# Second attention of a fused two-block kernel: the values become the stationary operand in 32-column tiles, and the score maxima run up to two tiles ahead

**Profile.** One profiled execution on the slowest core, in us unless ns is written; L12 is line 12 of the kernel. 1 busy time (PEld: TensorE's weight loads), 2 busy tenths in 40 slices (PEclk: granted clock), 3 DMA queues, 4 the chain that ended last, 5 costly groups with the idle time before them and its releaser, 6 DMA issues. The chain is left out here.

```text
span 371.5 us, 5571 instructions
## 1 busy us (share of the span) xinstructions
PE 301.5 (81%) x1762; PEld 221.1 (60%) x1770; DVE 257.8 (69%) x653; ACT 135.1 (36%) x239; POOL 107.4 (29%) x85
## 2 busy tenths in 40 slices
PE   0479899779999999999789997599888888665774
PEld 0234345568889888988655554167666666533454
DVE  5749998256568767679787779922564567589893
ACT  1147676141452354243224445732222213221221
POOL 8307999920322430101341114000011111113210
PEclk9999999599999999999999999956998889887885
DMA  5900000000000002000000000000000000000000
GB/s 173 270 29 1 0 0 0 2 0 0 2 3 0 0 0 58 0 0 3 1 0 2 0 2 2 0 0 2 0 3 0 2 0 2 1 0 0 14 14 28
DMA packets 9531, 5.68 MB, mean 15 GB/s; under 512 B 2181, under 2 KB 9000, under 8 KB 9512
## 3 DMA queue, kind: packets, MB, share of 16 engines
q1 hardware_dynamic: 8720, 4.30, 4.3%
q10 hardware_dynamic: 791, 1.14, 1.0%
HBM read 4.92 MB, written 0.52 MB: 15 GB/s over the span
## 5 line engine op out<-in xcount | busy, mean ns | idle before, releaser
L1681 PE MATMUL outs<-big,pe_room 128*128 128x96 f32 x256 | 39.5, 311 | 4.8 <-ACT pe_room L687 4.8
L1681 PEld LDWEIGHTS outs<-big,pe_room 128*128 128x128 f32 x256 | 35.4, 218 | 10.1 <-ACT pe_room L687 6.9
L387 POOL TENSOR_TENSOR rn<-ssq,mhalf 128x24 f32 (+1 forms) x8 | 33.2, 4169 | 11.2 <-DVE ssq L818 11.2
L687 ACT ACTIVATE pe_room<-scores 128x1024 f32<-128x1024 f32 x16 | 16.3, 1027 | 54.1 <-PE scores L1651 54.1
L859 DVE TENSOR_REDUCE negmax<-ring 128x2 bf16<-128x512 f32 x32 | 22.1, 690 | 16.5 <-PE ring L1399 15.2
L1430 PE MATMUL outs<-big,pe_room 128*128 (+1 forms) x256 | 33.2, 275 | 0.0
L1430 PEld LDWEIGHTS outs<-big,pe_room 128*128 128x128 f32 x256 | 31.0, 191 | 0.5
L461 POOL TENSOR_TENSOR rstd<-vpe,mhalf 128x1 f32<-128x1 f32 x8 | 4.8, 599 | 90.5 <-DVE vpe L1137 90.5
L391 POOL TENSOR_TENSOR qkn<-big,rn 128x1536 f32<-128x1536 f32 x8 | 22.1, 2763 | 17.1 <-PE ring L1380 17.0
L563 ACT ACTIVATE halves<-ring 64x512 fp32r<-64x512 f32 x16 | 9.5, 591 | 41.0 <-PE ring L1380 40.9
L1416 PE MATMUL scores<-halves 128*128 128x256 f32 x64 | 24.0, 374 | 0.4 <-DVE mblk L866 0.4
(11 more groups left out here) (258 smaller groups left out, 750.2 us busy)
## 6 DMA issues: line engine op xcount, KB each, us to landing
cst<-in_consts ACTq DMA_DIRECT2D x1, 518.0 KB, 3.4
c_rows<-in_ctx SPq DMA_DIRECT2D x1, 512.0 KB, 6.4
qkn<-in_w SPq DMA_DIRECT2D x1, 512.0 KB, 7.5
x_rows<-in_x SPq DMA_DIRECT2D x1, 512.0 KB, 6.3
wkv_s<-in_wkv SPq DMA_DIRECT2D x1, 512.0 KB, 3.9
out_rows<-x_rows SPq DMA_DIRECT2D x8, 64.0 KB, 1.6
bc<-in_vecs ACTq DMA_DIRECT2D x1, 384.0 KB, 7.0
qkn<-in_qweights SPq DMA_DIRECT2D x1, 384.0 KB, 6.4
```

The lines of the kernel that those rows point to most:

```text
L387: nc.gpsimd.tensor_tensor(rn[:, t, :], ssq[:, t, :], mhalf[:, :], ALU.pow).then_inc(normed, 1)
L687: nc.scalar.activation(pe_room[:, c * H * P:(c + 1) * H * P], S[c][:, :], ACT.Exp)\
L1681: last = mm(O[t % 2][:, h * V1:h * V1 + VN], pe_room[:, (j // 2) * H * P + at:(j // 2) * H * P + at + P], v1[:, t, m, h * V1:h * V1 + VN], ...
```

**Timings so far.**

- device time, median of 3 (lowest to highest): 372.34 us (372.16 to 372.84)
- profiled execution: device time, span: 373.37 us, 371.5 us
- mean granted TensorE clock: 0.915
- PE, PEld busy: 301.5 us (81%), 221.1 us (60%)
- DVE, ACT, POOL busy: 257.8 us (69%), 135.1 us (36%), 107.4 us (29%)

**Reference program.**

```
s_a = einsum('bhtd,bhkd->bhtk', q_a, k_a)
s_t = einsum('bhtd,bhkd->bhtk', q_t, k_t) * ratio_g
w = softmax(concatenate([s_a, s_t], axis=-1) / sqrt(HD), axis=-1)
out = einsum('bhtk,bhkd->bhtd', w, concatenate([v_a, v_t], axis=2))
out = lin(out, W_o, b_o)
x = out + x
xn = (x - mean(x)) / sqrt(var(x) + EPS) * gamma + beta
x = relu(lin(xn, W_ffn, b_ffn))          # added to the block's input
```

**Modification.** In the mix of the second attention the values of one head (128 keys x 32 columns) are now the stationary operand and the probabilities (128 keys x 128 rows) are streamed. Four heads write to the four groups of 32 output partitions, in the order of all four heads for the first half of the keys and then all four for the second. The result has heads as partitions, so ScalarE copies it to SBUF and two transposes on TensorE put it back before the division. ScalarE instead of VectorE now copies the transposed maxima, and the choice of the head moves into eight matmuls with masks (headrow) instead of four with ones. The first two maxima of a tile are taken two tiles ahead. The bias of the last linear layer becomes a matmul with a row of ones, and the addition of the epsilon moves from VectorE to GpSimd; the copy of the mean is gone. Semaphores, waits and the code behind the last tile are adapted (left out below).

```diff
-        max_bank = lambda t, j: (O[t % 2] if j % 2 else R[0])[:, :]
+        max_bank = lambda j: (R[0], O[1])[j % 2][:, :]
+        mix_rows = O[0][:, 2 * P:4 * P].rearrange("p (h n) -> p h n", n=32)
...
+                pool.wait_ge(z_moments, count(t, 1, 2))
+                nc.gpsimd.tensor_scalar(vpe[:, t:t + 1], mv[:, t % 2, 1:2], EPS, None, ALU.add).then_inc(z_eps, 1)
+                pool.wait_ge(z_eps, count(t))
+                nc.gpsimd.tensor_tensor(rstd[:, t:t + 1], vpe[:, t:t + 1], mhalf[:, 0:1], ALU.pow).then_inc(z_powed, 1)
...
+            def max_rows(t):
+                act.wait_ge(C.maxT, count(t))
+                act.wait_ge(C.shifted, count(t - 2))
+                nc.scalar.activation(mblk[t % 2][:, 0, :], R[0][:, 0:P], ACT.Copy).then_inc(C.maxT_ready, 1)
+
+            def mixed_heads(t):
+                act.wait_ge(C.mixed, count(t, 1, 2))
+                act.wait_ge(C.rows_ps, count(t - 1))
+                nc.scalar.activation(mixT, O[0][:, 0:2 * P], ACT.Copy).then_inc(C.mixT_ready, 1)
...
+            max_rows(0)
             for t in range(B):
                 exponentials1(t, 0)
                 if t >= 2:
@@ -700,6 +722,9 @@
                 if t >= 1:
                     outT(C, t - 1, P)
                 exponentials1(t, 1)
+                if t + 1 < B:
+                    max_rows(t + 1)
+                mixed_heads(t)
...
-                                        max_bank(t, j).rearrange("p (e n) -> p e n", e=2), axis=AX.X, op=ALU.max,
+                                        max_bank(j).rearrange("p (e n) -> p e n", e=2), axis=AX.X, op=ALU.max,
                                         negate=True).then_inc(C.maxed, 1)
 
-            def max_operand1(t):
-                dve.wait_ge(C.maxT, count(t))
-                dve.wait_ge(C.shifted, count(t - 2))
-                nc.vector.tensor_tensor(mblk[t % 2][:, 0:2, :], R[1][:, 0:P].unsqueeze(1).broadcast_to([P, 2, P]),
-                                        tilemask[:, :].unsqueeze(2).broadcast_to([P, 2, P]),
-                                        ALU.mult).then_inc(C.mblk_ready, 1)
-
             def divide1(t):
-                heads = O[t % 2][:, 0:H * V1].rearrange("p (h n) -> p h n", n=V1)
-                dve.wait_ge(C.mixed, count(t, 1, 2))
-                nc.vector.reciprocal(rden[:, :], heads[:, :, DH1]).then_inc(C.rdend, 1)
+                dve.wait_ge(C.rows_ps, count(t))
+                nc.vector.reciprocal(rden[:, :], mix_rows[:, :, DH1]).then_inc(C.rdend, 1)
                 dve.wait_ge(C.rdend, count(t))
                 dve.wait_ge(C.oT_ps, count(t - 1))
                 nc.vector.tensor_tensor(
-                    o_rows[:, 0:D].rearrange("p (h d) -> p h d", d=DH1), heads[:, :, 0:DH1],
+                    o_rows[:, 0:D].rearrange("p (h d) -> p h d", d=DH1), mix_rows[:, :, 0:DH1],
                     rden[:, :].unsqueeze(2).broadcast_to([P, H, DH1]), ALU.mult).then_inc(C.divided, 1)
...
-            def x4_biased(t):
+            def x4_added(t):
                 dve.wait_ge(zff_ps, count(t))
-                nc.vector.tensor_tensor(z_rows[:, t, :], R[1][:, D:2 * D], bc[:, BC_BFFN, :], ALU.add)\
-                    .then_inc(x4_moments, 1)
-
-            def x4_added(t):
-                dve.wait_ge(x4_moments, count(t, 0, 5))
-                nc.vector.scalar_tensor_tensor(out=x_rows[:, t, :], in0=z_rows[:, t, :], scalar=0.0,
+                nc.vector.scalar_tensor_tensor(out=x_rows[:, t, :], in0=R[1][:, D:2 * D], scalar=0.0,
                                                in1=x_rows[:, t, :], op0=ALU.max, op1=ALU.add).then_inc(x4_moments, 1)
...
             def x4_mean(t, par):
-                nc.vector.bn_aggr(mv[:, 2 + par, :], stat[:, 2 + par, :]).then_inc(x4_moments, 1)
-
-            def x4_variance(t, par):
-                dve.wait_ge(x4_moments, count(t, 3, 5))
-                nc.vector.tensor_copy(means[:, bass.ds(t, 1)], mv[:, 2 + par, 0:1])
-                nc.vector.tensor_scalar(vpe[:, bass.ds(t + B, 1)], mv[:, 2 + par, 1:2], EPS, None, ALU.add)\
-                    .then_inc(x4_moments, 1)
+                dve.wait_ge(x4_moments, count(t, 1, 3))
+                nc.vector.bn_aggr(mv[:, B + t, :], stat[:, 2 + par, :]).then_inc(x4_moments, 1)
 
             def attend1_vecs(t):
...
-                maximum1(t + 1, 0)
-                maximum1(t + 1, 1)
+
+                if t + 1 < B:
+                    maximum1(t + 1, 2)
+                    maximum1(t + 1, 3)
                 if t >= 1:
                     save_z(t - 1)
                 if t >= 2:
-                    x4_biased(t - 2)
+                    x4_added(t - 2)
                 if t >= 1:
                     dve.wait_ge(C.y_ready, count(t - 1))
-                maximum1(t + 1, 2)
-                if t >= 1:
                     z_sums(t - 1, (t - 1) % 2)
                 if t >= 2:
-                    x4_added(t - 2)
-                    dve.wait_ge(x4_moments, count(t - 2, 1, 5))
+                    x4_sums(t - 2, t % 2)
                 if t >= 1:
-                    dve.wait_ge(z_moments, count(t - 1, 0, 3))
-                maximum1(t + 1, 3)
-                if t >= 1:
+                    dve.wait_ge(z_moments, count(t - 1, 0, 2))
                     z_mean(t - 1, (t - 1) % 2)
                 if t >= 2:
-                    x4_sums(t - 2, t % 2)
-                    dve.wait_ge(x4_moments, count(t - 2, 2, 5))
-                if t >= 1:
-                    z_variance(t - 1, (t - 1) % 2)
-                max_operand1(t + 1)
-                if t >= 2:
                     x4_mean(t - 2, t % 2)
-                    x4_variance(t - 2, t % 2)
+                if t + 2 < B:
+                    maximum1(t + 2, 0)
+                    maximum1(t + 2, 1)
+                divide1(t)
                 if t >= 1:
                     z_normalized(t - 1, (t - 1) % 2)
-                divide1(t)
...
+                    pe.wait_ge(C.maxT_ready, count(t - 1))
                 elif j == 1:
-                    pe.wait_ge(C.divided, count(t - 2))
+                    pe.wait_ge(C.maxed, count(t - 1, 3, 4))
                 else:
                     pe.wait_ge(C.maxed, count(t, j - 2, 4))
                 rows = slice(32 * j, 32 * j + 32)
-                dst = max_bank(t, j).rearrange("p (e m n) -> p e m n", e=2, m=2)
+                dst = max_bank(j).rearrange("p (e m n) -> p e m n", e=2, m=2)
                 for m in range(2):
...
                 pe.wait_ge(C.maxed, count(t, 3, 4))
-                mm(R[1][:, 0:P], negmax1[t % 2][:, :, :].rearrange("p j r -> p (j r)"), ident_bf[:, :], start=True,
+                mm(R[0][:, 0:P], negmax1[t % 2][:, :, :].rearrange("p j r -> p (j r)"), ident_bf[:, :], start=True,
                    stop=True).then_inc(C.maxT, 1)
...
-                pe.wait_ge(C.mblk_ready, count(t))
+                pe.wait_ge(C.maxT_ready, count(t))
                 pe.wait_ge(rope_sum, 8)
                 pe.wait_ge(C.expd, count(t - 1, 1, 2))
                 pairs = [(S[j // 2][:, (j % 2) * 512:(j % 2 + 1) * 512], slice(32 * j, 32 * j + 32)) for j in range(4)]
-                for bank, rows in pairs:
-                    mm(bank.rearrange("p (m c) -> p m c", m=2), ones_bf[rows, :],
-                       mblk[t % 2][rows, 0:2, :].rearrange("p e n -> p (e n)").unsqueeze(1).broadcast_to([32, 2, 2 * P]),
-                       start=True, stop=False)
+                for e in range(2):
+                    for bank, rows in pairs:
+                        mm(bank.rearrange("p (m e n) -> p e m n", m=2, e=2)[:, e, :, :], headrow[rows, e, :],
+                           mblk[t % 2][rows, 0, :].unsqueeze(1).broadcast_to([32, 2, P]), start=e == 0, stop=False)
...
-                mm(R[1][:, D:2 * D], zT[par], w1T[:, WF, :], start=True, stop=True).then_inc(zff_ps, 1)
+                mm(R[1][:, D:2 * D], ones_row[:, :], bc[0:1, BC_BFFN, :], start=True, stop=False)
+                mm(R[1][:, D:2 * D], zT[par], w1T[:, WF, :], start=False, stop=True).then_inc(zff_ps, 1)
...
-            def mix1(t, heads):
-
-
-                pe.wait_ge(C.expd, count(t, heads[0] // 4, 2))
-                for h in heads:
-                    j, e = h // 2, h % 2
-                    for m in range(2):
-                        at = (((j % 2) * 2 + m) * 2 + e) * P
-                        last = mm(O[t % 2][:, h * V1:h * V1 + VN],
-                                  pe_room[:, (j // 2) * H * P + at:(j // 2) * H * P + at + P],
-                                  v1[:, t, m, h * V1:h * V1 + VN], start=(m == 0), stop=(m == 1))
-                return last
+            def mix1(t, c):
+
+
+                pe.wait_ge(C.expd, count(t, c, 2))
+                if c == 0:
+                    pe.wait_ge(C.divided, count(t - 1))
+                for m in range(2):
+                    for h in range(4 * c, 4 * c + 4):
+                        j, e = h // 2, h % 2
+                        at = c * H * P + (((j % 2) * 2 + m) * 2 + e) * P
```

(118 more changed lines are left out.)

**Forecast.** TensorE was taken to set the pace where the change acts. Seven periods going from 9.9 to 6.7 us save 3.2 x 7 = 22 us, the end cancelling: 372.3 - 22 gives 350 us, range 342 to 361.

**Effect.** The edit saved 7.3% of the run time.

| | before | after |
|---|---|---|
| median (lowest to highest) | 372.59 us (370.66 to 381.39) | 345.57 us (342.38 to 347.95) |
| ratio, 95% interval | | 0.9275 (0.9240 to 0.9311) |
| span of the profiled execution | 371.5 us | 345.9 us |
| first to last first-half exponentials, seven periods | 69.1 us | 42.9 us |
| ahead of them | 244.4 us | 247.0 us |

A forecast was written before the change was run, and what follows sets the result against it.

The forecast's parts named there:

- four column groups overlap: In the mix on TensorE: if column groups overlap, half a mix costs about 0.5 us, saving 3 us a tile.
- The length of a tile's path at the high clock: Second attention: shifted scores, two exponentials, half a mix, copy and transposes of a tile come to 5 to 6 us.
- What was added on the path: Per tile: ScalarE copy of the mix, two transposes, extra mask and bias matmuls, estimated at 1.3 us.
- VectorE's work too would come to 5 to 6 us a tile: In the second attention, VectorE's own work, after losing about 1 us, was put at 5 to 6 us a tile.
- the prediction's own row: Profile of the kernel before, second attention: VectorE is busy only 4.9 of 10 us, TensorE 8.7.
- TensorE will wait more often, so I expect the low clock for a good part, and 6.7 us per tile: Seven periods of the second attention: more waits bring the low clock, 6.7 us per tile, saving 3.2 us each.
- a gain and a loss of about 1 us that cancel: Behind the last tile: VectorE saves about 1 us of small operations and gives it back in the longer last mix.
- The feared outcome: Column groups do not overlap, half a mix stays 2 us, each period gains 1.1 us: 380 us; chance of slower 0.05.

**Why the prediction was right.**

**Outcome.** Forecast were 350 us and a range of 342 to 361; measured were 345.6 us. The kernel became 27 us faster because a tile of the second attention went from 9.87 to 6.13 us on average, seven times. The main cause is the new mix, which takes 1.3 us of TensorE a tile instead of 4, together with an order of work, the first two maxima of a tile taken two tiles ahead, with which the granted clock stays at 1.00. Neither does it alone. With the old mix put back alone the kernel took 363.3 us, about 18 more than the changed one; with the two-ahead maxima taken out alone it took 371.0 us, about 25 more, almost the whole gain.

**The forecast that four column groups overlap was right, its size a little low.** About 0.5 us was forecast for half a mix and 0.65 measured. With the stationary values made 128 columns wide, so that nothing can overlap, half a mix took 2.05 us, a tile 8.26 us instead of 5.62, and the kernel 366.2 us. That run widens the weight loads too (1.86 us busy for half a mix in place of 0.38). That the groups overlap is seen from float32 matmuls without groups in the same kernel: 128 of their streamed columns take 0.107 us, by which the 16 instructions of half a mix would take about 1.7 us one after another (an estimate), and they take 0.65. The Trainium skill, page "TensorEngine Tiling (Array Packing)", section "When to Use Tiling", names this swap: exchange the stationary and the streamed operand where the streamed side has 32 columns, and use four column tiles. This trace agrees that it pays, by a factor of 3.1 (2.02 to 0.65).

**The length of a tile's path at the high clock was right, its parts in part by luck.** 5 to 6 us were forecast, from the scores, two exponentials, half a mix, the copy and the transposes; 5.62 were measured. In the chain of one tile stand one exponential (1.0 us) and both halves of the mix (1.3), and 1.1 us of the last linear layer's and the output projection's matmuls between them, which the forecast path left out. What was added on the path was sized well: 1.3 us forecast, and copy (0.40), transposes (0.44) and bias (0.41) make 1.25 us, and the eight mask matmuls hold the scores back no longer than the four before did (0.23 us). The forecast that VectorE's work too would come to 5 to 6 us a tile did not come true. It is busy 17.3 of 22 us in the stretch after the fourth tile's start, 4.4 us a tile, and is not in the chain; the prediction's own row (4.9 us busy in 10 us, less 1 us) would have given about 4.

**The failed step is "TensorE will wait more often, so I expect the low clock for a good part, and 6.7 us per tile".** The average is 6.13 us, and from the fourth tile to the end of the stage the clock is 1.00 without a break; only the first two periods (15 us) run at the low clock, where before it was the first (12 us). The step reasoned from shorter work to longer waits, and left out that the early maxima remove the long wait of a tile. In the kernel before, TensorE waited 0.8 to 1.0 us for the last maximum in each tile from the second on; after, its longest wait for VectorE in a steady tile is 0.4 us (a weight load's). This term is 0.6 us a tile, 4 of the 4.4 us by which the forecast was too high.

**The early maxima had no term of their own, and that was the gap in the reasoning.** What they shorten on the path is small: a tile without them takes 6.47 us at the high clock, 0.85 more than with them. What goes with them is large. Without them TensorE waits 0.79 us for the first maximum, the clock falls to 0.50 in the fourth tile and stays there, and a tile takes 10.4 us. Six useless matmuls put into that wait brought the clock back to 1.00, the tile to 6.47 us and the kernel from 371.0 to 350.4 us. So of the 25 us that the early maxima are worth beside the new mix, about 20 are the clock and 5 the path. That the wait by itself brings the low clock is not shown: with the old mix in the new order TensorE waited 0.88 us in each tile and the clock stayed at 1.00, and with that mix's streamed columns cut from 96 to 32 it was 0.50 in a tile in which TensorE did not wait.

**The clock's share in the kernel before was smaller.** Eight useless matmuls in its wait of 1.0 us brought three tiles from 10.4 to 8.8 us and the kernel to 369.6 us (ratio 0.991, interval 0.987 to 0.995). The seven periods took 69.1 us before, 57.8 with the old mix in the new order, and 42.9 after: 14.9 us are the new mix (2.4 us in a steady tile, 8.03 to 5.62) and 11.3 the rest of the change. Of these 11.3, 4.8 are the clock in three tiles, and most of the others a shorter tile at the same clock (8.83 to 8.03 in a steady one). The split holds for this order of steps only: all of the change without the early maxima was worth nearly nothing (371.0 us).

**Around the stage.** Forecast was a gain and a loss of about 1 us that cancel. In the two traces the part behind the start of the last exponentials is 2.0 us shorter, and the part ahead of the first 2.6 us longer. Of those 2.6, 2.0 are there already at 215 us, ahead of all work that the change touches: the clock between 60 and 110 us was 0.86 in one execution and 0.90 in the other. Of the other 0.6 us, 0.3 come with the copy of the first tile's maxima, which ScalarE starts later than VectorE did, and 0.3 between the masks and the end of the scores, where more matmuls stand. Why the part behind is shorter was not looked into. No run isolated the bias matmul or the epsilon on GpSimd.

**The feared outcome did not come.** 380 us was named for column groups that do not overlap and leave half a mix at 2 us. With half a mix at 2.05 us the kernel took 366.2 us, still below the time before: a tile took 8.26 us at a clock of 1.00, where the forecast had added 1.1 to the old 9.9 and taken nothing off for the new order and the clock. What could have made the change fruitless was something else: the new mix without the new order.

**What to carry to other kernels.**

When TensorE's work in a stage is shortened, price the stage at both clock levels: here a tile at the low one took 10.4 us and at the high one 6.47, more than the mix itself had saved. A float32 matmul with 128 stationary and at most 96 streamed columns was bound by its weight loads here; exchanging the two and using column groups took two thirds off the mix (4 us a tile to 1.3), and about half with the copy and the two transposes counted. To find out whether a wait costs by itself or by the clock, fill it with matmuls that compute nothing and look at the period again. That tells what the clock costs, not what brought it down.

**What the runs showed of the hardware.**

- A fuller TensorE did not have the higher clock. In the old mix with 32 streamed columns it was busy for 12.8 of 12.8 us at 0.50, and with 96 columns for 7.12 of 8.0 us at 1.00, with the same number of instructions and the same order. At the high level half a mix took nearly the same time with both (1.97 and 2.02 us), yet the kernel took 387.9 and 363.3 us. So 24 us were the clock; why it was granted to the one and not to the other is not shown here.
- A wait went with the low clock in one kernel and not in another. Without the early maxima, TensorE waited 0.79 us in a tile of 6.47 us at 1.00; in the tile behind it the clock fell to 0.50 and stayed there to the end of the stage, and with the wait filled it stayed at 1.00. With the old mix in the new order waits of 0.88 us stood in tiles of 8.03 us, all at 1.00.
- Float32 matmuls with 128 rows in four column groups run side by side: 16 instructions of 128 streamed columns took 0.65 us, where 0.107 us for each would make 1.7, and 1.08 us at the low clock. With 128 stationary columns, and so no groups and wider loads, they took 2.05 us.
